# Experts in blocks of 16 by 8 rows: four spread routing tiles a chunk in place of 44

## The edit

The rows of the experts are put into another order on the host: a block of 128 rows holds 8 rows of each of 16 experts, where before it held one or two or three whole or partial experts. Eleven blocks in a row then use the same 16 experts, and one onehot matrix and one spread tile serve all eleven. The loops over four blocks become straight code of 44 blocks on PE, ACT and DVE; the loop over chunks stays. The onehot input shrinks from 44 to 4 matrices.

```diff
+SE = 16
+SR = 128 // SE
+SB = EI // SR
+NS = NE // SE
-        onehot_s = sb("onehot_s", [128, RR * 128], F16)
+        onehot_s = sb("onehot_s", [128, NS, 128], F16)
@@ ACT
-            with act.Fori(2, RR // RU) as turn:
-                turn_of_blocks(turn * RU + RS)
...
-                with act.Fori(0, RR // RU) as turn:
-                    turn_of_blocks(n + turn * RU + RS)
+                for r in range(RR):
+                    silu(n + (RS + r), r)
+                    high(n + (RS + r - 1), r + 1)
@@ DVE
-                    dve.wait_ge(s_rwe, routed + 1)
-                    v.tensor_tensor(h_f[:, k % 2, :], gu[:, k % 2, :], bank(4 + k % 2), ALU.mult).then_inc(s_h, 1)
+                    c, r = routed
+                    if r % SB == 0:
+                        wait(dve, s_rwe, NS * c + r // SB + 1)
+                    v.tensor_tensor(h_f[:, k % 2, :], gu[:, k % 2, :], bank(4 + r // SB % 2), ALU.mult).then_inc(s_h, 1)
@@ PE
-            def expand(n, c, k, block):
-                wait(pe, s_h, n - 1)
-                t.matmul(bank(4 + k % 2), onehot_s[:, bass.ds(block * 128, 128)], rwt[:, bass.ds(c * CT, CT)],
+            def expand(c, q):
+                wait(pe, s_h, c * RB + RS + SB * (q - 1) if q > 1 else (c - 1) * RB + RS + SB * (q + 3))
+                t.matmul(bank(4 + q % 2), onehot_s[:, q, :], rwt[:, bass.ds(c * CT, CT)],
                          start=True, stop=True).then_inc(s_rwe, 1)
+            def routed(c, r):
+                n = c * RB
+                gate_and_up(n + (RS + r), c, r, r)
+                if r % SB == 2 and r // SB + 1 < NS:
+                    expand(c, r // SB + 1)
+                if r == 0:
+                    wait(pe, s_yc, c)
+                down(n + r, r, RR + r if r < RS else r - RS, start=r == 0)
@@ PE, chunks 1 to 7
                     gate_and_up(c * RB + k, c, k, RR + k)
                     down(c * RB + k - 2, k, RR - 2 + k, stop=k == 1)
-                for k in range(RU):
-                    first_turn(c, k)
-                turns(c)
+                    if k == 0:
+                        expand(c, 0)
+                for r in range(RR):
+                    routed(c, r)
@@ host
+    q, i, k = np.ogrid[0:NS, 0:SB, 0:128]
+    order = ((SE * q + k // SR) * EI + SR * i + k % SR).reshape(NE * EI)
-    onehot = (p % NE == np.arange(RR * 128)[None, :] // EI).astype(np.float16)
+    onehot = (p[:, :, None] % NE == SE * np.arange(NS)[:, None] + np.arange(128) // SR).astype(np.float16)
```

More of the change, by code:

```diff
@@ L253, in _ @@
             sp.dma_start(sel_s[:, :, :, :], sel).then_inc(s_sel, 16)
-            sp.dma_start(onehot_s[:, :], onehot).then_inc(s_oh, 16)
+            sp.dma_start(onehot_s[:, :, :], onehot).then_inc(s_oh, 16)
             for k in range(WB):
@@ L604, in y_copy @@
                 a.activation(y_s[:, :], bank(6), ACT.Copy).then_inc(s_yc, 1)
-            def turn_of_blocks(first):
-                for k in range(RU):
-                    silu(first + k, k)
-                    high(first + (k - 1), k + 1)
             silu(0, 0)
@@ L615, in _ @@
             high(0, 0)
-            for k in range(2 * RU):
-                silu(RS + k, k)
-                if k == 4:
+            for r in range(RR):
+                silu(RS + r, r)
+                if r == 4:
                     exp_gate(NC - 1, TAIL)
-                high(RS + k - 1, k + 1)
-                if k == 2:
+                high(RS + r - 1, r + 1)
+                if r == 2:
                     copy_x2t(NC - 1, TAIL)
                     high_x2t(NC - 1, tail("x2t") + 1, TAIL)
-            with act.Fori(2, RR // RU) as turn:
-                turn_of_blocks(turn * RU + RS)
             copy_rwt(NC - 1, TAIL)
@@ L875, in output, with block @@
                                 ALU.add).then_inc(s_fin, 1)
-            def block(c, r, k):
-                gate_up(c * RB + r + (RS + k), k)
-                hidden(c * RB + r + (RS + k), k, c * RR + r + k)
+            def block(c, r):
+                gate_up(c * RB + (RS + r), r)
+                hidden(c * RB + (RS + r), r, (c, r))
             def shared_blocks(c):
@@ L889, in _ @@
             x2_moments(NC - 1, tail("wo") + 1, TAIL)
-            block(0, 0, 0)
+            block(0, 0)
             norm_x2(NC - 1)
-            TURNS = 6
-            for r in range(1, TURNS * RU):
-                block(0, r, 0) if r % 2 == 0 else block(0, r - 1, 1)
+            for r in range(1, RR):
+                block(0, r)
                 if r == 6:
@@ L908, in _ @@
                     weigh_experts()
-            with dve.Fori(TURNS, RR // RU) as turn:
-                for k in range(RU):
-                    block(0, turn * RU, k)
             with dve.Fori(1, NC) as c:
                 shared_blocks(c)
-                with dve.Fori(0, RR // RU) as turn:
-                    for k in range(RU):
-                        block(c, turn * RU, k)
+                for r in range(RR):
+                    block(c, r)
                 output(c - 1)
@@ L1196, in y_transpose @@
                 ins.then_inc(s_yt, 1)
-            def first_turn(c, k):
+            def routed(c, r):
                 n = c * RB
-                gate_and_up(n + RS + k, c, k, k)
-                expand(n + RS + k, c, k, k)
-                if k == 0:
+                gate_and_up(n + (RS + r), c, r, r)
+                if r % SB == 2 and r // SB + 1 < NS:
+                    expand(c, r // SB + 1)
+                if r == 0:
                     wait(pe, s_yc, c)
[L1204 to L1213, removed]
+                down(n + r, r, RR + r if r < RS else r - RS, start=r == 0)
             gate_and_up(0, 0, 0, RR)
@@ L1219, in _ @@
             attention_out(NC - 1, tail("wo"), TAIL)
-            for k in range(RU):
-                first_turn(0, k)
-                if k == 2:
+            expand(0, 0)
+            for r in range(RR):
+                routed(0, r)
+                if r == 2:
                     x2_transpose(NC - 1, tail("x2t"), TAIL)
-                if k == 3:
+                if r == 3:
                     gate(tail("gate"), TAIL)
-            turns(0)
             routing_transpose(NC - 1, tail("rwt"), TAIL)
@@ L1252 @@
     pad = np.zeros((WC - NE * EI - SI, D), np.float32)
-    rows_g = np.concatenate([np.asarray(L0_ffn_Wg).reshape(NE * EI, D), np.asarray(L0_ffn_Sg), pad])
-    rows_u = np.concatenate([np.asarray(L0_ffn_Wu).reshape(NE * EI, D), np.asarray(L0_ffn_Su), pad])
-    rows_d = np.concatenate([np.asarray(L0_ffn_Wd).transpose(0, 2, 1).reshape(NE * EI, D), np.asarray(L0_ffn_Sd).T, pad])
+    q, i, k = np.ogrid[0:NS, 0:SB, 0:128]
+    order = ((SE * q + k // SR) * EI + SR * i + k % SR).reshape(NE * EI)
+    rows_g = np.concatenate([np.asarray(L0_ffn_Wg).reshape(NE * EI, D)[order], np.asarray(L0_ffn_Sg), pad])
+    rows_u = np.concatenate([np.asarray(L0_ffn_Wu).reshape(NE * EI, D)[order], np.asarray(L0_ffn_Su), pad])
+    rows_d = np.concatenate([np.asarray(L0_ffn_Wd).transpose(0, 2, 1).reshape(NE * EI, D)[order], np.asarray(L0_ffn_Sd).T, pad])
     w_all = np.concatenate([rows_g.T, rows_u.T, rows_d.reshape(RB, 128, D).transpose(1, 0, 2).reshape(128, RB * D)], 1)
```

## The computation

```python
# x: 32 x 128 tokens of 128; 64 experts with inner size 88, 8 chosen a token, and 2 shared
x = x + attention(layernorm(x), ctx, ctx, mask)
h = layernorm(x).reshape(4096, 128)
rw = route(h, gate_w, gate_bias)          # 4096 x 64, zero where an expert was not chosen
expert_out = vmap(lambda g, u, d: (silu(h @ g.T) * (h @ u.T)) @ d.T)(Wg, Wu, Wd)
routed = einsum('eth,te->th', expert_out, rw)
shared = (silu(h @ Sg.T) * (h @ Su.T)) @ Sd.T
out = x + (routed + shared).reshape(32, 128, 128)
```

## Baseline

| | |
|---|---|
| median of 3 runs | 1210.2 us (1206.4 to 1213.81) |
| profiled execution | 1207.5 us, span 1205.7 us |
| PE busy | 1123.0 us, 93% |
| DVE / ACT / POOL busy | 788.0 / 591.0 / 561.6 us |
| chain that ended last | PE 84%, DVE 9%, issue 4% |
| granted clock | 0.976 |

### Its profile

How to read it: one execution, slowest core, us unless ns; L and a number is a source line. 1 busy time by engine, 2 the same in 40 slices (tenths; PEclk the granted TensorE clock), 3 DMA queues, 4 the chain that set the end, 5 groups by cost and what they waited for, 6 DMA issues and landing times.

```text
span 1205.7 us, 28981 instructions
## 1 busy us (share of the span) xinstructions
PE 1123.0 (93%) x8464; PEld 560.4 (46%) x8464; DVE 788.0 (65%) x1520; ACT 591.0 (49%) x1013; POOL 561.6 (47%) x545
## 2 busy tenths in 40 slices
PE   6988888888887899999999999999999999999998
PEld 3555555555564334444444444444444444444443
DVE  3467778677676786666666666666666666666665
ACT  3444544444433545555555555555555555555554
POOL 5144244243310455555555555555555555555554
PEclk8998999898897999999999999999999999999999
DMA  4011221121100000000000000000000000000000
GB/s 162 20 53 40 55 57 41 54 57 26 33 2 1 1 0 0 1 0 0 9 0 0 0 9 0 0 9 0 0 9 0 0 0 9 0 0 9 0 0 17
DMA packets 25705, 20.30 MB, mean 17 GB/s; under 512 B 2000, under 2 KB 25424, under 8 KB 25552
## 3 DMA queue, kind: packets, MB, share of 16 engines
q1 hardware_dynamic: 25680, 19.96, 5.7%
HBM read 17.86 MB, written 2.10 MB: 17 GB/s over the span
## 4 chain that ended last, share of the span: by engine, by line
PE 84%; DVE 9%; issue 4%; ACT 2%; POOL 1%; DVEq 0%; ACTq 0%; POOLq 0%
PE ps L1168 20%; PE ps L1170 19%; PE ps L1169 19%; PE ps L1041 6%; PE ps L1183 6%; PE ps L993 2%; PE ps L1020 2%; PE ps L1027 1%; PE ps L990 1%; DVE score L739 1%; PE ps L958 1%; DVE sum_r L708 1%; PE ps L1005 1%; PE ps L946 1%; PE ps L960 1%
## 5 line engine op out<-in xcount | busy, mean ns | idle before, releaser
L422 POOL TENSOR_TENSOR k_st<-p_s,q_st 128x512 f16<-128x512 f32 x368 | 426.7, 1160 | 403.2 <-ACT q_st L599 386.2
L594 ACT ACTIVATE p_s<-ps 128x512 f32<-128x512 f32 x368 | 219.7, 597 | 381.1 <-PE ps L1170 380.7
L860 DVE TENSOR_TENSOR p_s<-p_s,ps 128x512 f32<-128x512 f32 x368 | 253.0, 688 | 220.7 <-PE ps L1170 150.0
L1168 PE MATMUL ps<-x2t_hi,w_hi 128*128 (+1 forms) x736 | 279.9, 380 | 1.8 <-ACT rwt L528 1.2
L869 DVE TENSOR_TENSOR p_s<-p_s,ps 128x512 f32<-128x512 f32 x352 | 242.2, 688 | 60.1 <-DVE p_s L860 39.7
L1169 PE MATMUL ps<-x2t_lo,w_hi 128*128 (+1 forms) x736 | 279.2, 379 | 0.0
L1170 PE MATMUL ps<-x2t_hi,w_lo 128*128 (+1 forms) x736 | 279.2, 379 | 0.0
L599 ACT ACTIVATE q_st<-p_s 128x512 f16<-128x512 f32 x368 | 228.9, 622 | 11.0 <-DVE p_s L869 9.1
L1168 PE MATMUL ps<-q_st,w_hi 128*128 128x512 f16 x368 | 139.6, 379 | 7.5 <-POOL k_st L422 6.7
L1170 PE MATMUL ps<-q_st,w_lo 128*128 128x512 f16 x368 | 139.5, 379 | 0.0
L1169 PE MATMUL ps<-k_st,w_hi 128*128 128x512 f16 x368 | 139.5, 379 | 0.0
(11 more groups left out here) (128 smaller groups left out, 1087.0 us busy)
## 6 DMA issues: line engine op xcount, KB each, us to landing
w_in<-w_all_dram SPq DMA_DIRECT2D x48, 184.0 KB, 2.4
x_in<-x_dram SPq DMA_DIRECT2D x8, 256.0 KB, 3.3
c_in<-ctx_dram SPq DMA_DIRECT2D x8, 256.0 KB, 3.7
m_in<-mask_dram SPq DMA_DIRECT2D x8, 256.0 KB, 2.8
out_dram<-xn SPq DMA_DIRECT2D x8, 256.0 KB, 2.3
onehot_s<-onehot_dram SPq DMA_DIRECT2D x1, 1408.0 KB, 10.2
sel_s<-sel_dram SPq DMA_DIRECT2D x1, 512.0 KB, 7.2
cst<-consts_dram SPq DMA_DIRECT2D x1, 98.0 KB, 3.3
```

The costliest lines, as they stand in the source:

```text
L422: g.tensor_tensor(h_lo[:, k % 2, :], h_f[:, k % 2, :], h_hi[:, k % 2, :], ALU.subtract).then_inc(s_hl, 1)
L594: a.activation(sg[:, k % 2, :], bank(k % 2), ACT.Silu).then_inc(s_sg, 1)
L860: v.tensor_tensor(gu[:, k % 2, :], sg[:, k % 2, :], bank(2 + k % 2), ALU.mult).then_inc(s_gup, 1)
L1168: t.matmul(out, w_hi[:, w_at], a, start=start, stop=False)
```

## On the chip

The edit saved 4.4% of the run time.

| | before | after |
|---|---|---|
| median | 1212.0 us (4 runs, 1206.4 to 1215.7) | 1158.0 us (4 runs, 1155.4 to 1161.8) |
| ratio, 95% interval | | 0.956 (0.951 to 0.961) |
| profiled execution | 1207.5 us | 1159.8 us, span 1158.0 |
| PE busy, matmuls | 1123.0 us, 8464 | 1072.1 us, 8144 |
| DVE / ACT / POOL busy | 788.0 / 591.0 / 561.6 us | 787.5 / 590.7 / 563.0 us |

The kernel became faster by 54 us. The other engines do the same work as before; only PE lost 320 matmuls.

The account below looks back on a forecast made before the run. PE was taken as the limit before, then the chain through ACT and POOL: seven chunks give 37 us and the first 4, so 1210 - 41, about 1168 us, range 1150 to 1183.

Parts of the forecast that it names:

- a chain: Expert stage, gate matmul through silu, f16 copy, POOL's subtraction to down matmuls: two blocks at least 4.09 us, 2.04 a block.
- From POOL's end to the down matmul: Signal from POOL's subtraction to PE's down matmuls, put at 0.1 us as an estimate.
- From the rounding's end to POOL's start: Part of the chain read from one block: f16 copy starts on ACT at 858.34, POOL's subtraction at 859.17.
- the gain of seven chunks: Expert stage: each chunk falls to 94.9 us, 5.3 less; seven chunks give 37 us.
- The first chunk: First pass of the expert stage, where DVE's routing work already holds PE up: gain put at 4 us.
- the four spread matmuls that are left: Spread matmuls still in each chunk on PE: said to fall mostly into the new gaps.
- The smaller onehot load: Loading fewer onehot matrices: effect taken as zero, as was that of the unrolled code.
- The feared other side: Straight-line chunk code on PE and ACT stalls instruction supply, 8 us a chunk or more, ending near 1230 us; slower chance 0.03.
- PE has no gap: Expert stage before: PE busy 100.09 of 100.20 us a chunk, so all removed spread matmuls lie on the path.
- gaps at the turns of the inner loop: Inner loop turns in each chunk: perhaps 1 us saved, beside 8.6 us of matmuls, if PE stayed the limit.

## Looking back

### Why the prediction was right, and which terms were off

**The main cause.** The change takes 40 of 44 spread matmuls out of every chunk (one of eight passes, 46 blocks each), on an engine that had nearly no gap. A chunk went from 100.31 to 93.74 us. In the changed kernel with POOL's subtraction cut to 256 of its 512 columns, so that PE waits for nothing, the chunk is 90.65 us: 9.7 less than before, which is 40 x 0.2155 = 8.6 us of matmuls and 1.0 of small gaps. With the subtraction halved in the kernel before as well, the difference is 99.29 - 90.65 = 8.64 us, the matmuls alone. The kernel before with only its loops written out, all spread matmuls kept, brought only 0.6 us a chunk, 4.7 us in the whole expert stage.

**Why a third of it was not paid out.** The prediction said that the shortened block would run into a chain: gate matmuls, silu on ACT, the rounding of the block before behind it in ACT's order, POOL's subtraction, down product, two blocks at least 4.09 us. This holds. In the trace after, from a gate matmul at 852.05 the silu starts at 852.90, the rounding at 853.39, POOL at 854.15, the down matmul at 855.37 and the next gate but one at 856.02: 3.97 us, where eighteen matmuls need 3.88. From the next gate at 854.08 it is 4.05 us, to 858.13. Halving POOL's step took 3.1 us off the chunk; halving the silu, which is a link only by ACT's order, took off 2.65; halving DVE's product with the routing weights took off nothing (93.70 us), as the rounding stood behind the silu anyway. That the buffer of POOL's result holds the chain back instead does not fit the trace: the down product that frees it ended 2.0 us before POOL started, in the one block in four or so for which the profile names PE as what POOL waited for.

**The terms that were mis-sized.** The chain was put at 4.09 us for two blocks, 2.04 us a block, and a chunk at 94.9 us. Four blocks lasted 8.02 us in the trace, 2.005 each, and a chunk 93.74. Two terms were too long. From POOL's end to the down matmul the prediction took 0.1 us; where PE waited it was 0.05 to 0.07. From the rounding's end to POOL's start it had 0.21 us from the one block that it read; between 600 and 1100 us this lag was 0.13 or 0.14 us in half of the blocks and 0.21 or 0.22 in the other half, in the kernel before and in the one after. The block read happened to have a long one. Both together turn 2 x 4.09 = 8.18 us into 8.02, 0.08 by each. What sets the two lengths of the lag was not tested. A chunk was shorter by 1.2 us than forecast, 8 us over seven, and before it had been 100.31 us and not 100.2; so the gain of seven chunks was 46.0 us where 37 was forecast. The first chunk, held up by DVE's routing work by the prediction's account, gained 4.7 us where 4 was put. PE did wait there for POOL and DVE, 4.7 us between 400 and 490 us before and 7.1 after, but no run tested what held them up, so that this term came out close is no proof of its reason.

**What else it held.** The prediction let the four spread matmuls that are left fall mostly into the new gaps, and a block with one took 2.15 or 2.16 us, where a block in which PE waited took 2.01 to 2.11. The smaller onehot load was taken as zero, and nothing in the trace speaks against it: the attention part was 2.9 us longer, not shorter, in the profiled execution, within its scatter from 382.8 to 391.9 us. The feared other side, that code for a whole chunk would starve PE at each pass by 8 us or more, did not come: with the loops written out and nothing else changed a chunk is 0.6 us shorter. The Trainium skill, in "Runtime: NRT & Kernel Launch", section "Instruction fetch mechanics", says that a sequencer fetches straight code ahead while it executes, at a mostly hidden cost, and that a taken branch to a target outside its window stalls; this trace agrees with the first part, and shows no stall at the turn of the chunk, where the gate matmul follows the transposes after 0.43 us, just their length.

**A step that failed.** "PE has no gap" was not quite so. With POOL's step halved the kernel before also got faster, by 1.0 us a chunk and 9 us in all (1200.6 us). Of these, 0.43 us were two late down products near the start of a chunk, and 0.54 were gaps at the turns of the inner loop, which the prediction had put at perhaps 1 us. The window's 100.09 busy us of 100.20 counts overlapping spans of pipelined matmuls, and so hides gaps of less than about 0.16 us between them (a matmul shows 0.379 us and the next may start after 0.2155).

### What to carry to other kernels

Work taken off a full engine pays until the shortened period meets the next chain; add that chain up from a timeline, over several blocks, before counting the gain in full, with the in-order neighbours of each step in it, for here a silu of another block was a link and a product of the same block was not. Where a wait is put down to one engine, check when that engine's work was over. Look at the starts of matmuls and not at PE's busy share to see whether PE waits. Halving one suspected step at a time, in the kernel before as well, tells links from bystanders.

### What the runs showed of the hardware

- Matmuls of 512 columns with a weight load before each started every 0.2155 us at the full granted clock (1.00, the level of 2.4 GHz). The Trainium skill, "TensorE: Matmul & The Clock Gate", section "Step-by-step: what each phase is for", gives 512/2.4 and about 2.5 ns, measured 215.7 ns; the trace agrees.
- POOL's subtraction took 1160 ns for 512 columns and 672 for 256: by these two, 1.9 ns a column and some 180 ns fixed. ACT's silu took 597 and 384 ns: 0.83 ns a column, 171 ns fixed. DVE's product took 0.69 and 0.42 us.
- ACT started the rounding 0.50 us after the start of a silu that shows 0.60, so two neighbours on ACT overlap by about 0.1 us.
- POOL started its subtraction 0.13 or 0.14 us after the end of ACT's rounding in half of the blocks and 0.21 or 0.22 us in the others, in every kernel of this study (600 to 1100 us). Why there are two lengths was not tested.
- The turns of the inner loop left gaps of 0.04 to 0.08 us on PE; they vanished with straight code, and in the kernel before they vanished also when only POOL's step was halved. Why the shorter step hides the turn was not tested.
